# Cross-attention with experts: the mask added by VectorE with the least of each head, exponentials in place in SBUF

## The diff under test

The mask no longer goes through TensorE. GpSimd prepares it once in float32, 0 or 1e9, instead of two float16 halves. VectorE adds it to the scores of one head and takes that head's least in the same operation, eight operations for a unit where one reduction stood; the sums go to `ex` in SBUF, and ScalarE takes the exponentials there, in place. VectorE signals after each four heads: ScalarE begins with the first four, and TensorE writes the next scores once VectorE has read all eight, where it waited for the exponentials before. VectorE now waits for the readers of `ex` two units back, which ScalarE did before.

```diff
-        neg = sb("neg", [P, 2, 2, TT, SK], F16)
+        neg = sb("neg", [P, 2, TT, SK])
...
-                        pool.wait_ge(s_done, UNITS * (a.n - 1))
+                        pool.wait_ge(min_done, 2 * UNITS * (a.n - 1))
...
-                    pool.tensor_scalar(neg[:, a.par, 0, :, :], mask_in[:, a.par, :, :], -1.0, MASK_HI, ALU.add, ALU.mult)
-                    pool.tensor_scalar(neg[:, a.par, 1, :, :], mask_in[:, a.par, :, :], -1.0, MASK_LO, ALU.add,
-                                       ALU.mult).then_inc(neg_done, 1)
+                    pool.tensor_scalar(neg[:, a.par, :, :], mask_in[:, a.par, :, :], -1.0, MASKED, ALU.add, ALU.mult).then_inc(neg_done, 1)
...
             def exp_unit(b, j):
                 u = unit(b, j)
-                act.wait_ge(min_done, u + 1)
-                if after(u - 1):
-                    act.wait_ge(mult_done, u - 1)
-                    act.wait_ge(sum_done, u - 1)
                 for h in range(HC):
-                    ins = act.activation(ex[:, j % 2, SK * h:SK * h + SK], ps_s[:, h // HB, SK * (h % HB):SK * (h % HB) + SK], ACT.Exp,
+                    if h % HB == 0:
+                        act.wait_ge(min_done, 2 * u + 1 + h // HB)
+                    ins = act.activation(ex[:, j % 2, SK * h:SK * h + SK], ex[:, j % 2, SK * h:SK * h + SK], ACT.Exp,
                                          bias=mn[:, j % 2, h:h + 1], scale=-1.0)
...
             def scores(b, j):
-                    pe.wait_ge(neg_done, b.n + 1)
                 if after(u):
-                    pe.wait_ge(exp_done, 2 * u)
+                    pe.wait_ge(min_done, 2 * u)
...
-                        pe.matmul(ps_s[:, n, 0:HB * SK], q[rows_n, b.par, c, P * t:P * t + P], kblk[rows_n, b.par, c, m, :],
-                                  start=(i == 0), stop=False)
-                for n in range(2):
-                    for m in range(2):
-                        ins = pe.matmul(ps_s[:, n, 0:HB * SK].rearrange("p (h k) -> p h k", h=HB), diag16[:, :],
-                                        bcast(neg[:, b.par, m, t, :], 1, HB), start=False, stop=(m == 1))
+                        ins = pe.matmul(ps_s[:, n, 0:HB * SK], q[rows_n, b.par, c, P * t:P * t + P], kblk[rows_n, b.par, c, m, :],
+                                        start=(i == 0), stop=(i == 2))
                 ins.then_inc(s_done, 1)
...
             def least(b, j):
                 u = unit(b, j)
                 dve.wait_ge(s_done, u + 1)
-                if after(2 * (u - 1)):
-                    dve.wait_ge(exp_done, 2 * (u - 1))
-                dve.tensor_reduce(mn[:, j % 2, :].rearrange("p (n h) -> p n h", n=2),
-                                  ps_s[:, :, 0:HB * SK].rearrange("p n (h k) -> p n h k", h=HB), AX.X, ALU.min).then_inc(min_done, 1)
+                if j == 0:
+                    dve.wait_ge(neg_done, b.n + 1)
+                if after(u - 1):
+                    dve.wait_ge(mult_done, u - 1)
+                    dve.wait_ge(sum_done, u - 1)
+                for h in range(HC):
+                    ins = dve.tensor_tensor_reduce(ex[:, j % 2, SK * h:SK * h + SK], ps_s[:, h // HB, SK * (h % HB):SK * (h % HB) + SK],
+                                                   neg[:, b.par, j // DC, :], 1.0, LARGEST, ALU.add, ALU.min, mn[:, j % 2, h:h + 1])
+                    if h % HB == HB - 1:
+                        ins.then_inc(min_done, 1)
```

More of the change, by code:

```diff
@@ L52 @@
 EPS = 1e-5
-MASK_SCALE = 32768.0
-MASK_HI, MASK_LO = 30512.0, 5.578125
+MASKED = -1e9
+LARGEST = 3.0e38
 GROUPS = [(0, 512), (512, 512), (1024, CAP - 1024)]
@@ L134, in moe_kernel @@
         c16 = sb("c16", [P, 4, P], F16)
-        diag16 = sb("diag16", [P, P], F16)
         ones16 = sb("ones16", [P, P], F16)
@@ L963, in _ @@
             dve.tensor_copy(c16[:, 3, :], cst[:, C_ONE:C_ONE + P])
-            dve.tensor_scalar(diag16[:, :], ident, -MASK_SCALE, None, ALU.mult)
             dve.wait_ge(w_loaded, NW)
```

## What the kernel has to compute

```python
def _L0_xattn_ref(query, key_in, value, group_prob, mask, ...):
    q, k, v = ...                      # (b, 16, 256, 16), (b, 16, 77, 16) twice
    logits = jnp.einsum('bhqd,bhkd->bhqk', q, k) / jnp.sqrt(dh)
    neg = (1.0 - mask.astype(q.dtype)) * -1000000000.0     # mask: (64, 256, 77), 0 or 1
    logits = logits + neg[:, None, :, :]
    attn = jax.nn.softmax(logits, axis=-1)
    attn = attn * group_prob[:, None, :, :]
    out = jnp.einsum('bhqk,bhkd->bhqd', attn, v)
    return out.transpose(0, 2, 1, 3).reshape(b, s, 256) @ wo_k + wo_b

x = x + _L0_xattn_ref(_layernorm(x), ctx_1024, ctx_1024, fside_BxSxS2_0, mask_BxSxS2_ik1, ...)
x = x + _L0_ffn_ref(_layernorm(x), ...)   # gate, top 2 of 32, gelu(x @ w1 + b1) @ w2 + b2
```

## Where the time went without the edit

| what | value |
| --- | --- |
| time, median of 3 (lowest to highest) | 3024.1 us (3021.37 to 3024.73) |
| the profiled execution: its time, its span | 3025.95 us, 3024.2 us |
| granted TensorE clock, mean of the span | 0.98 |
| busy over the span: PE, PEld, DVE, ACT, POOL | 95%, 73%, 68%, 58%, 48% |
| busy tenths in the attention (300 to 1,100 us): PE, DVE, ACT, POOL | 9, 8, 8, 6 |

### One profiled run, no edit

The page is one execution under the profiler, slowest core; times in us unless marked ns, Lnnn a source line. Parts: engine busy times, 40 slices in busy tenths (PEclk is TensorE's granted clock), DMA queues, the critical chain, the costliest instruction groups (busy, mean ns, idle before and its releaser), DMA issues.

```text
span 3024.2 us, 71858 instructions
## 1 busy us (share of the span) xinstructions
PE 2878.1 (95%) x26306; PEld 2212.0 (73%) x26306; DVE 2052.7 (68%) x5399; ACT 1764.0 (58%) x4355; POOL 1465.4 (48%) x1867
## 2 busy tenths in 40 slices
PE   5789999999999999959999999999999999999998
PEld 3677888888888888837767676767777676767676
DVE  4567888888888888856565656566665656566664
ACT  3568888888888888844444444444444444444443
POOL 2356666666666666643434243433434342434333
PEclk8789999999999999979999999999999999999999
DMA  8762323222222222234545444554545454445542
GB/s 285 270 227 84 86 89 89 86 82 83 82 77 79 77 75 76 70 88 83 108 81 106 85 94 92 98 95 83 104 84 109 80 100 92 93 94 96 97 79 30
DMA packets 429762, 301.54 MB, mean 100 GB/s; under 512 B 267862, under 2 KB 368504, under 8 KB 429412
## 3 DMA queue, kind: packets, MB, share of 16 engines
q1 hardware_dynamic: 349460, 186.08, 23.9%
q0 software_dynamic: 57856, 67.12, 13.4%
q10 hardware_dynamic: 22096, 43.75, 4.0%
HBM read 122.24 MB, written 134.74 MB: 85 GB/s over the span
## 4 chain that ended last, share of the span: by engine, by line
PE 79%; DVE 5%; SPq 5%; ACT 4%; issue 3%; DMA 3%; POOL 0%; ACTq 0%; DVEq 0%; POOLq 0%
PE ps_s L719 9%; PE ps_s L721 8%; PE ps_s L720 8%; PE ps_t L721 6%; PE ps_t L719 6%; PE ps_t L720 6%; PE ps_s L750 5%; SPq L376 5%; PE ps_s L746 4%; PE ps_v L777 4%; ACT sb_ex L547 3%; DVE sb_mn L992 3%; PE ps_v L719 3%; PE ps_v L721 3%; PE ps_v L720 3%
## 5 line engine op out<-in xcount | busy, mean ns | idle before, releaser
L671 ACT ACTIVATE sb_g<-ps_s,sb_b1e 128x512 f32<-128x512 f32 (+1 forms) x768 | 458.5, 601 | 360.5 <-PE ps_s L721 355.3
L515 POOL TENSOR_TENSOR sb_spare<-sb_spare 1x1 f32<-1x1 f32 x320 | 177.8, 556 | 977.1 <-ACT sb_y L681 976.5
L547 ACT ACTIVATE sb_ex<-ps_s,sb_mn 128x77 f32<-128x77 f32 x2048 | 469.4, 341 | 163.1 <-DVE sb_mn L992 163.1
L719 PE MATMUL ps_s<-sb_xT,sb_w_hi 128*128 128x512 f16 (+1 forms) x1536 | 519.3, 338 | 26.6 <-DMA sb_xT<-slot_table 16.0
L516 POOL DMA_INDIRECT out_x<-sb_y,sb_toki x320 | 500.9, 1565 | 59.4 <-issue 59.4
L720 PE MATMUL ps_s<-sb_xT,sb_w_hi 128*128 128x512 f16 (+1 forms) x1536 | 517.6, 337 | 0.0
L721 PE MATMUL ps_s<-sb_xT,sb_w_lo 128*128 128x512 f16 (+1 forms) x1536 | 517.6, 337 | 0.0
L681 ACT ACTIVATE sb_y<-sb_z,sb_eww 128x256 f32<-128x256 f32 x320 | 162.5, 508 | 589.9 <-DVE sb_z L1215 589.9
L1204 DVE TENSOR_TENSOR sb_h_lo<-sb_g,sb_h_hi 128x512 f16<-128x512 f32 (+1 forms) x768 | 450.6, 587 | 26.4
L435 POOL TENSOR_TENSOR sb_pg<-sb_ex,sb_gp 128x616 f32<-128x616 f32 x256 | 355.3, 1388 | 174.5 <-ACT sb_ex L547 171.6
L720 PE MATMUL ps_t<-sb_w_lo,sb_h_hi 128*128 128x256 f16 x1536 | 418.7, 273 | 0.0
(11 more groups left out here) (173 smaller groups left out, 6675.3 us busy)
## 6 DMA issues: line engine op xcount, KB each, us to landing
slot_table<-sb_h_lo ACTq DMA_DIRECT2D x20, 2072.0 KB, 9.2
sb_w1st<-in_w SPq DMA_DIRECT2D x32, 1024.0 KB, 5.6
sb_w2st<-in_w SPq DMA_DIRECT2D x32, 1024.0 KB, 5.4
sb_xin<-in_x SPq DMA_DIRECT2D x64, 256.0 KB
sb_res<-in_x SPq DMA_DIRECT2D x64, 256.0 KB, 3.3
out_x<-sb_x SPq DMA_DIRECT2D x64, 256.0 KB, 2.2
sb_kblk<-sb_kc SPq DMA_DIRECT2D x512, 9.6 KB, 1.9
out_x<-sb_y,sb_toki POOLq DMA_INDIRECT x320, 3.9
```

What stands on the lines that cost most here:

```text
L547: ins = act.activation(ex[:, j % 2, SK * h:SK * h + SK], ps_s[:, h // HB, SK * (h % HB):SK * (h % HB) + SK], ACT.Exp, bias=mn[:, j % 2, h: ...
L671: act.activation(g32[:, f % 2, 0:n], up_bank(f)[:, 0:n], ACT.Gelu, bias=b1e[:, par, f:f + 1], scale=1.0 / WS).then_inc(gelu_done, 1)
L719: pe.matmul(o, a_hi, b_hi, start=first, stop=False)
```

## Forecast, written ahead of the run

VectorE was taken to become the attention's bound: 20.0 us of work and about 0.8 us of waits make 20.8 us a batch, 1.7 us more, times 64 is 109 us; 3130 us predicted, between 3010 and 3230 us.

## On the chip

The edit cost 1.8% of the run time.

The changed kernel takes 3077.2 us (median of 4, 3075.78 to 3079.41) against 3024.4 us for the kernel before beside it: a ratio of 1.0177, 95% interval 1.0161 to 1.0193. It is 53 us slower.

The account below looks back on a forecast made before the run.

Parts of the forecast that it names:

- 0.72 us of matmuls off a unit: Attention, TensorE: dropping four mask matmuls saves 135.5 us over 189 units, 0.72 us a unit or 2.9 us a batch.
- 0.225 us on a head and 1.8 us on a unit: Attention, VectorE: eight operations at 0.145 us plus 0.08 us for writing the least, 1.1 us more a unit than before.
- The 0.145 us estimated for the sum alone: Attention, VectorE: one operation of 77 elements, estimated from 0.13 us for a PSUM operation of 64 elements.
- VectorE's work rises from 15.6 to 20.0 us a batch: Attention, VectorE: 4.4 us more a batch, above the old pitch of 19.05 us, so TensorE's gain can't be used.
- the batch takes 20.8 us and the kernel 3130 us: Attention step with about 0.8 us of waits left: 1.7 us more a batch, times 64 is 109 us.
- The rival that the forecast named: Attention: least at no cost, VectorE 17.4 us a batch, ring about 18.5 us, kernel 2990 us; faster by over 0.2% had 0.21.
- ScalarE's work stays: Attention, ScalarE: its work was taken as unchanged by the change.

## Afterwards

### Why the kernel became slower, and what of the prediction held

The main cause of the measured loss is TensorE's clock, not VectorE's load. A step of the attention is the work on one batch of four units. In each step TensorE waited 1.41 us for VectorE to make the low float16 half of q (0.20 us before the change), and in 38 of 43 steps the granted clock was 0.50 for 3.4 us around or behind the end of that wait, that is 1.2 GHz instead of 2.4 GHz. From 300 to 1,150 us that makes 37 whole stretches, 126 us at half speed. Half of it, 63 us or 1.5 us in each of 42 steps, is an upper estimate of what was lost; the mean step grew by 1.2 us, from 19.1 to 20.2 us.

Two things show it. The first is in the trace of the changed kernel: in five steps the clock stayed at 1.00 behind a wait of the same 1.37 or 1.38 us, and they took 19.1 us in the mean against 20.4 us for the 37 in which it fell. Without the fall the step is about as short as the old one, though the wait is there. The second is a run: with twelve useless matmuls put into that gap, and nothing taken away, the clock was 0.99 to 1.00 and the kernel took 3015.1 us instead of 3077.2 us, below the 3026.0 us of the kernel before. With VectorE's order changed so that the low half of q came ahead of the fourth masked least, it took 3006.5 us.

The Trainium skill, "TensorE: Matmul & The Clock Gate", in its part on the HAM clock gate, says that the gate knows two levels, full rate and half rate. By that rule, a stretch between them is a mixture of both; the trace agrees: the microseconds behind the gap read 0.51, 0.50 and 0.50, the one in which the clock came back 0.78, and the ones around them 1.00.

It took both halves of the change to open the gap. With the mask's matmuls left out and VectorE as before, TensorE waited 0.39 us a step, the clock held, and the kernel took 2943.9 us. With VectorE's eight operations, the exponentials in place in SBUF and the matmuls kept, it waited 0.94 us, the clock held in all but one step of 43, and the kernel took 3060.3 us. By the sum of the two, -82 and +34 us, the change should have taken 2978 us; it took 3077.2 us. The matmuls had delayed TensorE, and the shorter reduction had kept VectorE ahead of it; the change lets TensorE come earlier and VectorE later to the same meeting. Not all of the missing 99 us is the clock: with the gap filled the kernel was still 37 us above that sum.

Point by point:

- That the change takes 0.72 us of matmuls off a unit, 2.9 us a batch: right, or nearly so. In the trace of the kernel before four of them one behind another held TensorE 0.66 us. Without them the step fell by 1.2 us and the kernel by 82 us.
- That VectorE spends 0.225 us on a head and 1.8 us on a unit: wrong, and this is the term that was mis-sized. A head takes 0.16 us start to start, a unit 1.27 us (721.75 to 723.02). The least does come out through an instruction of its own, 82 ns long, but the next head's sum starts at the same moment (721.91 for both), so it costs almost nothing. The 0.145 us estimated for the sum alone was near. The Trainium skill, "VectorE: DVE Perf Modes", under two Vector instructions with no wait between them, says that an operation that writes out its accumulator is two instructions; the trace agrees, with 1416 of each.
- That VectorE's work rises from 15.6 to 20.0 us a batch and becomes the bound: wrong. It rose to 738.5 / 850 x 20.23 = 17.6 us, and VectorE idled 2.6 us in the mean step. In the step shown it waited 2.09 us for scores, just behind the time in which TensorE ran at half clock.
- That the batch takes 20.8 us and the kernel 3130 us: the step was 20.2 us and the kernel 3077.2 us, a loss of 53 us where about 106 us were forecast. The direction was forecast, but by luck: with the clock held, the same work on VectorE gave a kernel 11 us faster than the one before. The clock was no term of the forecast at all; it was taken as full. The rival that the forecast named put VectorE at 17.4 us and the kernel at 2990 us. Its price for VectorE was nearly right; it lacked the clock too.
- That ScalarE's work stays: not quite. The exponentials read SBUF now and hold ScalarE 262 ns instead of 229 ns each, 32 in a step; its work rose from 16.0 to 16.8 us a step. The Trainium skill, same page, under the TRN2 errata, gives ScalarE a larger fixed cost from SBUF than from PSUM, 224 against 172 cycles. An estimate from that page would be 52 cycles at its 1.2 GHz, 43 ns; the trace agrees in sign and nearly in size, with 33 ns.

With the gap filled and the clock held, the change is worth 11 us, not 82, and the step of 19.2 us is as long as before the change. The twelve matmuls cost nothing that can be seen: the shortest steps with them take 18.8 us, as do the shortest of the changed kernel in which the clock held. What took the rest of TensorE's gain is open. VectorE has 2.0 us and ScalarE 0.8 us of extra work in a step, and the wait for the spread keys grew; these were not tried apart.

### What to carry to other kernels

When work is taken off TensorE in a ring with other engines, look for the point at which TensorE will now arrive early, and read the granted clock behind it: here a wait of 1.4 us brought 3.4 us at half speed in 38 of 43 steps, and it was the half speed that cost the time. Compare steps of one trace in which the clock fell with steps in which it held; the difference, here 1.2 us a step, is its price. On the other engine, put what TensorE waits for ahead of work that nobody needs at once; here swapping two neighbours in VectorE's order was worth 71 us with not one instruction less. Price a small operation by the distance from its start to the next start in a timeline, and an instruction that only reads out a result by whether the next one starts with it.

### What was not expected of the hardware

- The clock fell and came back in the same step, again and again, in an engine that was busy about 90% of the time: 0.50 for 3.4 us behind an idle stretch of 1.37 us in the step shown. The kernel that waited 0.94 us a step kept 0.99 to 1.00.
- The same wait of 1.38 us did not bring the fall every time: behind the one that ended at 886.83 us the clock fell, behind the next, at 907.21 us, it stayed at 1.00, and that step was 1.6 us shorter. What decides between them is not shown by these runs.
- Reading out the least of a head, 82 ns long, overlaps the next head's operation wholly: eight pairs of 233 and 82 ns took 1.27 us.
- Twelve matmuls of 256 columns in each step, whose result nobody uses, made the changed kernel 62 us faster.
